# Order of VectorE's work around turn 0, the split of the last chunk, square roots on ScalarE, and pairs added on GpSimd

## The edit

Six things change. (1) Five units instead of six are prepared ahead of turn 0; unit 5 moves into turn 0, and the plan of the others moves up by one unit. (2) The last chunk's first quarter becomes one full turn instead of two half turns, so there are 39 turns instead of 40. (3) Three of the four inverse square roots are no longer found by bits and three refinements on VectorE, but by a square root on ScalarE, a reciprocal and one refinement on VectorE; the first pair of row tiles is standardised on ScalarE. (4) For the last row tile GpSimd adds pairs of products, and TensorE sums 32 instead of 64. (5) In the first projections the last quarter of the contraction is done job by job. (6) The moments of the second norm's first half move behind the last turn, and some steps of VectorE and ScalarE change places.

```diff
@@ -83,9 +83,11 @@
 
 
 BOTH = ((0, HALF_ROWS), (HALF_ROWS, TB))
-STEPS = ([(0, lo, hi) for lo, hi in BOTH] + [(c, 0, TB) for c in range(1, CHUNKS - 1)] +
-         [(CHUNKS - 1, lo, hi) for lo, hi in BOTH])
-TURNS = [(c, nt, lo, hi) for c, lo, hi in STEPS for nt in range(NT)]
+HALF_TURNS_FROM = 1
+TURNS = ([(0, nt, lo, hi) for lo, hi in BOTH for nt in range(NT)] +
+         [(c, nt, 0, TB) for c in range(1, CHUNKS - 1) for nt in range(NT)] +
+         [(CHUNKS - 1, nt, 0, TB) for nt in range(HALF_TURNS_FROM)] +
+         [(CHUNKS - 1, nt, lo, hi) for lo, hi in BOTH for nt in range(HALF_TURNS_FROM, NT)])
 LAST = len(TURNS)
...
@@ -97,6 +99,12 @@
 def last_turn(chunk, row=None):
 
     return max(t for t, (c, _, lo, hi) in enumerate(TURNS) if c == chunk and (row is None or lo <= row < hi))
+
+
+def turn_that_held(turn):
+
+    _, nt, lo, hi = TURNS[turn]
+    return max((t for t in range(turn) if TURNS[t][1] == nt and TURNS[t][2] < hi and lo < TURNS[t][3]), default=-1)
 
 
...
@@ -381,7 +391,15 @@
                 to, of_queries, of_keys = difference_operands(u, pool_queries)
                 nc.gpsimd.tensor_tensor(to, of_queries, of_keys, ALU.subtract).then_inc(dif_ready_pool, 1)
 
-            steps = {"rows_bias": rows_bias, "product": product, "dif": difference}
+            def fold(rt):
+
+                half, quarter = divmod(rt, 2)
+                pool.wait_ge(prod_ready, products_by(False, (rt + 1) * TT))
+                pool.wait_ge(prod_ready_pool, products_by(True, (rt + 1) * TT))
+                both = prod[half][:, quarter * KT:(quarter + 1) * KT, :, :, :].rearrange("p h (two g) t d -> p two h (g t d)", two=2)
+                nc.gpsimd.tensor_tensor(both[:, 0], both[:, 0], both[:, 1], ALU.add).then_inc(folded, 1)
+
+            steps = {"rows_bias": rows_bias, "product": product, "dif": difference, "fold": fold}
             for step, n in POOL_ORDER:
                 steps[step](n)
 
@@ -461,6 +479,17 @@
                 nc.scalar.activation(zbuf[:, t % 2, lo:hi], zbuf[:, t % 2, lo:hi], ACT.Tanh,
                                      scale=GELU_C / G_SCALE).then_inc(tanh_ready, 1)
 
+            def deviation(half, norm):
+
+                act.wait_ge(variance_ready, 1 if norm == 1 else 2 + half)
+                nc.scalar.activation(stat[:, 44 + 2 * half:46 + 2 * half], stat[:, 32 + 2 * half:34 + 2 * half], ACT.Sqrt,
+                                     scale=-1.0).then_inc(deviation_ready, 1)
+
+            def standardise_x1(rt):
+                act.wait_ge(x1_shift_ready, 1)
+                nc.scalar.activation(rows[:, rt, :], rows[:, rt, :], ACT.Identity, bias=stat[:, 52 + rt:53 + rt],
+                                     scale=stat[:, 36 + rt:37 + rt]).then_inc(x1_ready, 1)
+
             def standardise(rt):
                 act.wait_ge(shift_ready, rt // 2 + 1)
@@ -469,7 +498,7 @@
             def inter_high(t):
                 _, nt, lo, hi = TURNS[t]
                 act.wait_ge(inter_ready, t + 1)
-                ge(act, down_ready, downs_before(t - NT + 1))
+                ge(act, down_ready, downs_before(turn_that_held(t) + 1))
                 nc.scalar.activation(inter[:, nt, 0, lo:hi], inter32[:, t % 2, lo:hi], ACT.Copy).then_inc(inter_hi, 1)
 
             for k in range(KT):
...
@@ -496,8 +525,11 @@
                 inter_high(t)
                 for u in units[:-1]:
                     weight_high(u)
-            for rt in (0, 1, 3):
+            deviation(0, 2)
+            for rt in (0, 1):
                 standardise(rt)
+            deviation(1, 2)
+            standardise(3)
 
 
@@ -649,11 +681,39 @@
                 dve.wait_ge(att_ready, rt + 1)
                 moments(rt, row_bank[rt], SCORE_SCALE)
 
+            def of_half(base, half):
+                return stat[:, base + 2 * half:base + 2 * half + 2]
+
+            def moment_of(half, which):
+                return stat[:, 24:32].rearrange("p (t two) -> p t two", two=2)[:, 2 * half:2 * half + 2, which]
+
+            def variance(half):
+
+                nc.vector.tensor_scalar(of_half(32, half), moment_of(half, 1), LN_EPS, -4.0, ALU.add,
+                                        ALU.mult).then_inc(variance_ready, 1)
+
+            def refined_root(half, norm):
+
+                y, t, v4 = of_half(36, half), of_half(40, half), of_half(32, half)
+                dve.wait_ge(deviation_ready, 1 if norm == 1 else 2 + half)
+                own.done(nc.vector.reciprocal(y, of_half(44, half)))
+                own.done(nc.vector.tensor_tensor(t, y, y, ALU.mult))
+                own.done(nc.vector.tensor_tensor(t, t, v4, ALU.mult))
+                own.done(nc.vector.scalar_tensor_tensor(y, t, 3.0, y, ALU.add, ALU.mult))
+
+            def shift(half):
+                return nc.vector.scalar_tensor_tensor(of_half(52, half), moment_of(half, 0), -1.0, of_half(36, half),
+                                                      ALU.mult, ALU.mult)
+
             def first_norm(half):
-                inverse_root(half)
-                for rt in (2 * half, 2 * half + 1):
-                    own.wait(but=1 - rt % 2)
-                    standardise(rt).then_inc(x1_ready, 1)
+                if half == 0:
+                    refined_root(0, 1)
+                    shift(0).then_inc(x1_shift_ready, 1)
+                else:
+                    inverse_root(1)
+                    for rt in (2, 3):
+                        own.wait(but=1 - rt % 2)
+                        standardise(rt).then_inc(x1_ready, 1)
 
             def add_ffn(half):
 
@@ -678,13 +738,8 @@
 
             def second_norm(half):
 
-
-                inverse_root(half)
-                own.wait()
-                first = 2 * half
-                mean = stat[:, 24:32].rearrange("p (t two) -> p t two", two=2)[:, first:first + 2, 0]
-                nc.vector.scalar_tensor_tensor(stat[:, 52 + first:54 + first], mean, -1.0, stat[:, 36 + first:38 + first],
-                                               ALU.mult, ALU.mult).then_inc(shift_ready, 1)
+                refined_root(half, 2)
+                shift(half).then_inc(shift_ready, 1)
                 if half == 1:
                     standardise(2).then_inc(out_ready, 1)
 
...
@@ -790,6 +845,8 @@
                 for kt in range(KT):
                     pe.wait_ge(x_hi, kt + 1)
                     pe.wait_ge(wqkv_hi, part * KT + kt + 1)
+                    if kt == KT - 1:
+                        break
                     for a, b in ((0, 0), (1, 0), (0, 1)):
                         if a == 1:
                             pe.wait_ge(wqkv_lo, part * KT + kt + 1)
@@ -797,10 +854,18 @@
                             pe.wait_ge(x_lo, kt + 1)
                         for k in JOBS_OF[part]:
                             col = (k - JOBS_OF[part].start) * P
-                            last = nc.tensor.matmul(job[k], wqkv[:, part, a, kt, col:col + P], xt[:, b, kt, :],
-                                                    start=(kt == 0 and a + b == 0), stop=(kt == KT - 1 and b == 1))
-                            if kt == KT - 1 and b == 1:
-                                last.then_inc(job_ready, 1)
+                            nc.tensor.matmul(job[k], wqkv[:, part, a, kt, col:col + P], xt[:, b, kt, :],
+                                             start=(kt == 0 and a + b == 0), stop=False)
+                for k in JOBS_OF[part]:
+                    col = (k - JOBS_OF[part].start) * P
+                    for a, b in ((0, 0), (0, 1), (1, 0)):
+                        if b == 1:
+                            pe.wait_ge(x_lo, KT)
+                        if a == 1:
+                            pe.wait_ge(wqkv_lo, (part + 1) * KT)
+                        last = nc.tensor.matmul(job[k], wqkv[:, part, a, KT - 1, col:col + P], xt[:, b, KT - 1, :],
+                                                start=False, stop=a == 1)
+                    last.then_inc(job_ready, 1)
 
             def project_values(pair):
                 if pair == 0:
@@ -864,14 +929,18 @@
                     pe.wait_ge(norm_ready, 2)
                 if rt == 3:
                     pe.wait_ge(dif_ready, differences_by_vector(UNITS))
-                ge(pe, prod_ready, products_by(False, (rt + 1) * TT))
-                ge(pe, prod_ready_pool, products_by(True, (rt + 1) * TT))
+                if rt in FOLDED_ROWS:
+                    pe.wait_ge(folded, FOLDED_ROWS.index(rt) + 1)
+                else:
+                    ge(pe, prod_ready, products_by(False, (rt + 1) * TT))
+                    ge(pe, prod_ready_pool, products_by(True, (rt + 1) * TT))
+                terms = KV_HEADS // 2 if rt in FOLDED_ROWS else KV_HEADS
                 for h in range(KT):
-                    for g in range(KV_HEADS):
+                    for g in range(terms):
                         last = nc.tensor.matmul(
                             row_bank[rt].rearrange("p (k h j) -> p k h j", k=KT, h=KT)[:, :, h, :],
```

(40 more changed lines are left out.)

## The computation

```python
def attn(x, Wq, bq, Wk, bk, Wv, bv, Wo, bo, R):          # x: 2 x 2048 x 512, 16 heads, 8 kv heads, D = 32
    q, k, v = x @ Wq.T + bq, x @ Wk.T + bk, x @ Wv.T + bv   # by head; q, k rotated (rotary)
    def feats(u):
        p = einsum('...d,ed->...e', u / max(norm(u), 1e-6), R)
        return concat([sin(p), cos(p)]) / sqrt(32)
    kv = einsum('bhsf,bhsd->bsfd', feats(k), v)             # a sum over heads, for each token
    return einsum('bhsf,bsfd->bhsd', feats(q), kv).reshape(b, s, 512) @ Wo.T + bo
def ffn(x, gate, up, down):                                 # packed 4-bit codes, scales by 32; 4096 wide
    gate, up = x @ dequant(gate).T, x @ dequant(up).T
    return (gelu_tanh(gate) * up) @ dequant(down).T
x = layernorm(x + attn(x))
x = layernorm(x + ffn(x))
```

## Baseline

| | before |
|---|---|
| device time, median of 3 runs | 380.87 us (369.28, 381.14, 380.87) |
| profiled execution: its time, and its span | 367.26 us, 365.5 us (cores 361.6 to 365.5) |
| TensorE busy | 341.4 us, 93% |
| VectorE busy | 317.8 us, 87% |
| ScalarE busy | 175.2 us, 48% |
| GpSimd busy | 27.6 us, 8% |
| scaling of one unit, VectorE, line 720 (x48) | 1216 ns each |
| low half of one unit, VectorE, line 731 (x18 in the largest group) | 1218 ns each |
| full product of a turn, VectorE, line 766 (x40, halves among them) | 584 ns each |

### One profiled run, no edit

One profiled execution on the slowest core, in us unless ns is written; L12 is line 12 of the kernel. 1 busy time (PEld: TensorE's weight loads), 2 busy tenths in 40 slices (PEclk: granted clock), 3 DMA queues, 4 the chain that ended last, 5 costly groups with the idle time before them and its releaser, 6 DMA issues.

```text
span 365.5 us, 5274 instructions; the slowest of 8 cores (361.6 to 365.5 us)
## 1 busy us (share of the span) xinstructions
PE 341.4 (93%) x1888; PEld 195.0 (53%) x1888; DVE 317.8 (87%) x667; ACT 175.2 (48%) x273; POOL 27.6 (8%) x21
## 2 busy tenths in 40 slices
PE   4999999999799999999999999999999999878990
PEld 1459499696577644444444444444444444545750
DVE  1399998999887989999999999999999999995576
ACT  2476829034325544654445545445554446532322
POOL 1401864300000000000000000000000000000000
PEclk9999999999989999999999999999999999996997
DMA  7994000024201334232332333314331232300003
GB/s 156 285 279 145 24 7 2 0 65 138 59 2 48 106 106 117 86 119 85 116 115 59 116 117 115 109 63 117 114 113 66 112 115 72 117 15 2 0 2 116
DMA packets 17546, 32.87 MB, mean 90 GB/s; under 512 B 1904, under 2 KB 2288, under 8 KB 17392
## 3 DMA queue, kind: packets, MB, share of 16 engines
q1 hardware_dynamic: 17520, 32.53, 29.9%
HBM read 31.48 MB, written 1.05 MB: 89 GB/s over the span
## 4 chain that ended last, share of the span: by engine, by line
PE 64%; DVE 23%; issue 6%; ACT 4%; DMA 1%; DVEq 0%; ACTq 0%
PE bank L897 38%; PE bank L907 17%; PE bank L800 5%; DVE weights L720 2%; PE bank L852 2%; DVE weights L731 2%; DVE zone_c L762 1%; PE bank L812 1%; DMA zone_a<-xblk 1%; DVE zone_a L731 1%; DVE zone_d L590 1%; DVE fp_bits L713 1%; DVE zone_c L766 1%; DVE bank L597 1%; PE bank L824 1%
## 5 line engine op out<-in xcount | busy, mean ns | idle before, releaser
L897 PE MATMUL bank<-x_transposed,zone_a 128*128 128x512 f16 (+1 forms) x384 | 67.5, 335 | 5.6 <-DVE zone_c L766 5.5
L897 PE MATMUL bank<-x_transposed,weights 128*128 128x256 f16 (+1 forms) x384 | 66.5, 332 | 2.7 <-DVE zone_c L766 2.7
L473 ACT ACTIVATE zone_d<-zone_c 128x512 f16<-128x512 f32 (+1 forms) x40 | 21.8, 545 | 84.0 <-DVE zone_c L766 84.0
L720 DVE SCALAR_TENSOR_TENSOR weights<-fp_bits,scale_ring 128x1024 f32<-128x1024 fp8e5 x48 | 58.4, 1216 | 0.2
L897 PEld LDWEIGHTS bank<-x_transposed,zone_a 128*128 128x128 f16 x384 | 38.5, 101 | 34.0 <-DVE zone_a L731 4.3
L897 PEld LDWEIGHTS bank<-x_transposed,weights 128*128 128x128 f16 x384 | 38.2, 100 | 30.2 <-issue 3.6
L897 PE MATMUL bank<-x_transposed,zone_b 128*128 128x512 f16 x192 | 42.7, 379 | 0.0
L449 ACT ACTIVATE weights<-weights 128x1024 f16<-128x1024 f32 x18 | 19.0, 1054 | 31.1 <-DVE weights L720 31.1
L907 PE MATMUL bank<-zone_a,zone_d 128*128 128x512 f16 x144 | 33.8, 383 | 0.0
L907 PE MATMUL bank<-weights,zone_d 128*128 128x512 f16 x144 | 33.7, 379 | 0.0
L755 DVE SCALAR_TENSOR_TENSOR zone_c<-zone_c,bank 128x512 f32<-128x512 f32 (+1 forms) x40 | 23.0, 576 | 12.1 <-ACT zone_c L455 12.0
(11 more groups left out here) (91 smaller groups left out, 447.2 us busy)
## 6 DMA issues: line engine op xcount, KB each, us to landing
code_ring<-codes SPq DMA_DIRECT2D x48, 256.0 KB, 3.0
scale_ring<-scales SPq DMA_DIRECT2D x48, 256.0 KB, 2.7
zone_a<-wqkv SPq DMA_DIRECT2D x8, 256.0 KB, 9.4
zone_a<-xblk SPq DMA_DIRECT2D x4, 256.0 KB, 8.7
rows<-x_rows SPq DMA_DIRECT2D x1, 1024.0 KB, 16.7
wo_rows<-wo SPq DMA_DIRECT2D x1, 1024.0 KB, 18.5
out<-rows SPq DMA_DIRECT2D x4, 256.0 KB, 2.0
rotary_table<-table SPq DMA_DIRECT2D x1, 512.0 KB, 8.5
```

Source lines behind the costliest of these rows:

```text
L473: nc.scalar.activation(inter[:, nt, 0, lo:hi], inter32[:, t % 2, lo:hi], ACT.Copy).then_inc(inter_hi, 1)
L720: nc.vector.scalar_tensor_tensor(by_nibble(two(W32, u, UW)), by_nibble(two(BITS, u, UW).bitcast(F8)), FP4_BITS * FFN_SCALE, two(SCL, u, UC ...
L897: last = nc.tensor.matmul(ps[:, lo:hi], hidden_weight(c, m, kt, a, nt), xt[:, h, kt, lo:hi], start=(kt == 0 and a + h == 0), stop=(kt == K ...
```

## Forecast, written ahead of the run

TensorE, busy in 93% of the span, was taken to bound the kernel, stopping where VectorE is late. Start 5, last chunk 8 and tail 1 sum to 14 us off 369.28 us, so 355 us, range 349 to 369 us.

## Timing with the edit

The edit saved 2.7% of the run time.

The kernel with the change takes 0.9733 of the time of the kernel before (95% interval 0.9677 to 0.9788). Its times were 358.5, 359.0 and 360.13 us, against 368.87 and 369.28 us before in the same comparison; that is about 9.9 us less (0.0267 of 369.1), where 14 us were forecast. The medians over all executions (359.56 and 375.07 us) also hold executions in which a die ran at a lower clock, so the ratio, and all that follows, uses undisturbed executions and undisturbed cores alone.

The account below looks back on a forecast made before the run.

Parts of the forecast that it names:

- the start: Ahead of and in the first feed-forward turns: 5 us off, 4 us kept after turn 1 gives some back, 1 us from earlier squares.
- Turn 0 would start 5 us sooner, and turn 2 at the full clock: Ahead of the feed-forward turns: unit 5 moved, shorter root, ScalarE standardising; turn 0 about 5 us sooner, turn 2's 4.45 us slowed.
- earlier squares in the first projections: In the first projections: squares done earlier were counted as 1 us saved.
- Nearly all of 8 us at the last chunk would go: Turns 32 and 33: waits of 1.67 and 3.80 us and a 5.28 us stretch; one unit left in full turn 32.
- The middle would keep its length: Between start and last chunk: VectorE waits only 0.64 us in 15.58 us for two turns, so the length stays.
- The folding of pairs would let TensorE keep up: Ahead of turn 0: folding pairs halves the 64 products that take 7.31 us, freeing 3.6 us of TensorE.
- The tail would save 1 us: In the tail at the end: the shorter roots save about 1 us.
- The way to a slower time, ScalarE on the path by its table loads: Both norms: table loads, hand-overs; VectorE never catches up unit 5's 3.5 us; about 378 us, slower by over 2% 0.04.

## Review

### Why the prediction was right in its direction and too large

The kernel got faster, as forecast, by 9.9 us and not by 14. The main cause is the end of the feed-forward part: counted from VectorE's last product of the attention on the same core, VectorE ends its last weight unit (one of 48 blocks of weights that it unpacks) 256.6 us later where it was 261.1 us, and TensorE then has 20.3 us left behind that unit instead of 25.4 us. Together TensorE's last matmul comes 9.6 us sooner (276.9 against 286.5 us). Of the 5.1 us less behind the last unit, 3.9 are the half turn that the full turn (the last chunk's first quarter as one turn of 512 rows instead of two of 256) took forward: five stretches of gate and up products came behind that unit, and now four. The rest goes with the clock and differs by core: before, the stretch behind a wait of 3.80 us took 5.28 us on core 0, where the last matmul came 26.2 us behind the last unit, and 2.78 us on cores 2 and 6, where it came 23.3 us behind. (On these two the difference to 20.3 is 3.0 us and not 3.9: before, TensorE began its next turn 0.9 us behind the unit's end, and after, it first has 1.9 us of down products in hand.) After the change every such stretch takes 2.78 us, on every core.

The step that failed is the start: 5 us were forecast to last from there, and 1.3 us did. Work of VectorE that was moved behind turn 0 still lay ahead of turn 8, and the weight unit that it does early for the end's sake had to be done there too.

All in us from the end of VectorE's last product, medians of undisturbed cores; the last column is from the last matmul to the end of the span:

| kernel | turn 0 starts | turn 8 starts (VectorE) | last unit ends | last matmul ends | tail |
|---|---|---|---|---|---|
| before | 29.8 | 63.9 | 261.1 | 286.5 | 9.7 |
| the change | 25.2 | 62.6 | 256.6 | 276.9 | 8.5 |
| before, with the full turn alone | 29.8 | 64.0 | 262.8 | 284.7 | 9.9 |
| before, with the plan one unit ahead alone | 29.8 | 66.1 | 259.3 | 283.9 | 9.7 |
| the change, without the full turn | 25.2 | 62.5 | 255.6 | 280.3 | 8.5 |
| the change, with the plan of before | 25.2 | 60.9 | 259.5 | 279.6 | 8.5 |
| the change, with unit 5 ahead of turn 0 | 28.6 | 64.4 | 258.4 | 278.7 | 8.5 |
| the change, without GpSimd's pairs | 25.5 | 63.2 | 257.1 | 277.4 | 8.5 |

- **What the parts are worth.** Taken away one at a time, the full turn costs 3.4 us, the plan of units moved up by one 2.7 us, unit 5 behind turn 0's start 1.8 us and the pairs of products that GpSimd adds 0.5 us of TensorE's last matmul. These need not add up to the 9.6 us, as the full turn was worth 3.4 us in the change and 1.8 us alone. Something is left for the shorter work ahead of turn 0: with unit 5 put back there, turn 0 still started 1.2 us sooner than before (28.6 against 29.8). That part, the shorter roots and the rows that ScalarE standardises, was not run by itself.
- **Turn 0 would start 5 us sooner, and turn 2 at the full clock: right.** It starts 4.5 us sooner (25.24 against 29.76), and turn 2 takes 2.78 us instead of 4.45.
- **The start would keep 4 us of that, and 1 us would come from earlier squares in the first projections: this step failed.** At turn 8 VectorE is only 1.3 us sooner. The windows from VectorE's last product to turn 0, and from there to turn 8, show where the rest went: on core 0 before, on core 5 of the change, and on core 0 of the change with the plan of units as before (columns: stretch, length, then TensorE, its weight loads, VectorE, ScalarE and GpSimd busy with counts, granted clock, share of DMA, GB/s):

```profile
68.33:98.09 29.76, 28.95 (x204) 23.36 (x202) 28.43 (x74) 10.46 (x14) 0.00 (x0) 1.00 0.31 80
98.09:132.32 34.23, 32.31 (x217) 22.25 (x218) 28.46 (x82) 15.89 (x36) 0.00 (x0) 0.95 0.19 55
```

```profile
67.59:92.83 25.24, 23.55 (x158) 18.30 (x157) 23.91 (x54) 11.17 (x16) 4.52 (x1) 1.00 0.27 84
92.83:130.15 37.32, 33.79 (x237) 22.77 (x235) 34.41 (x94) 18.32 (x39) 0.00 (x0) 1.00 0.24 72
```

```profile
67.82:93.04 25.22, 23.54 (x158) 18.29 (x157) 23.89 (x54) 11.23 (x16) 4.52 (x1) 1.00 0.30 84
93.04:128.67 35.63, 32.65 (x232) 22.42 (x230) 31.43 (x87) 16.92 (x37) 0.00 (x0) 1.00 0.25 61
```

- Turn 0 starts 4.5 us sooner because VectorE has 4.5 us less to do ahead of it (28.43 to 23.91 us), but most of that work only moved. Up to turn 8 VectorE was busy for 56.9 us before and is busy for 58.3 us after, and only its idle time is shorter, 4.2 us instead of 7.1. It was filled there with one more weight unit: by the start of turn 8 it has done unit 10, which before came in turn 8. With the plan of before in the changed kernel VectorE is busy for 55.3 us, and turn 8 starts 3.0 us sooner than before, nearer to the 4 us forecast; but from turn 8 to the last matmul it then takes 218.7 us, with the unit done early 214.3 us, and before it was 222.1 us (medians of what each core took). So the forecast counted twice: it took the start's gain nearly whole, and also the end's gain, which the start had to pay for. The 1.7 us that the unit costs at turn 8 bring back 4.4 us behind it. Of the 5 us, 1.7 went to that unit, 1.0 was not there to keep, and the 1.0 us of the earlier squares was not seen.
- **Nearly all of 8 us at the last chunk would go: right in size, 7.8 us** from turn 8 to the last matmul (222.1 to 214.3; by core from 6.1 us, where the clock had not fallen before, to 9.0 us on core 0). The count of units behind it was not: the forecast gave the first two half turns of that chunk three units, and on core 0 two whole ones and the low half of a third fell behind their start, where the change has one and the low half of a second. Neither part brings the 8 us alone. With the full turn alone the kernel took 369.67 us against 370.09: two units still lay in that turn, VectorE ended its last one 1.7 us later, and TensorE waited 2.77 us. Without the full turn TensorE waited 2.41 us, and 24.7 us of its own work lay behind VectorE's last unit (280.3 - 255.6) where the change has 20.3; a half turn, 3.9 us from one start to the next, is most of that.
- **The middle would keep its length: right.** From the start of turn 8 to that of turn 32, VectorE takes 186.7 us before (core 0, 63.98 to 250.72 behind the last product) and 186.4 us after (core 5, 62.56 to 248.97).
- **The folding of pairs would let TensorE keep up: not needed.** It brought the end of TensorE's projection forward by 1.6 to 2.1 us, not 3.6, as the last projection then waited 1.2 to 1.7 us for ScalarE's copy. It also held VectorE up for 1.1 to 1.2 us in one operation. Without it the kernel took 357.35 and 358.07 us, no more than with it.
- **The tail would save 1 us: right, 1.2 us** (9.7 to 8.5). Every kernel with the changed norm has the shorter tail; which of its steps saves what was not run apart.
- **The way to a slower time, ScalarE on the path by its table loads, did not come.** On core 5 of the change the load stands where ScalarE waits anyway, and VectorE waits 0.27 us for each of the two square roots in the last norm, as the timelines of ScalarE and VectorE show:

```profile
63.62 1.28 ACT L485 ACT_TABLE_LOAD   x1
72.26 0.21 ACT L485 ACTIVATE misc<-misc 128x2 f32<-128x2 f32 x1 [7.36 <-DVE misc L692]
...
342.05 1.28 ACT L485 ACT_TABLE_LOAD   x1
```

```profile
348.42 0.17 DVE L699 RECIPROCAL misc<-misc 128x2 f32<-128x2 f32 x1 [0.27 <-ACT misc L485]
```

  The Trainium skill, "ScalarE: Activation LUTs", section "What ACT_TABLE_LOAD costs", gives about 1283 ns for a load; the trace agrees, with 1.28 us.
- **What is left.** From VectorE's last product to the end the sum is 9.6 + 1.2 = 10.8 us, while the median span of the cores fell by 9.7 us (363.6 to 353.95). About 0.9 us of it is not seen in the span, as the median of VectorE's last product lies at 68.5 us after and at 67.6 us before. On the cores it lies from 67.0 to 69.3 us before and from 67.1 to 71.3 us after, so no gain of the reordered first projections can be read there, and none was isolated.

### What to carry to other kernels

Where a side engine feeds the main one with pieces, look at when it ends its last piece and how much main-engine work is then still to come: a piece done early in the idle time of the start is paid back at the end, and main-engine work belongs beside the last pieces, not behind them. Gains at the start and at the end of such a pipeline are not independent: count the side engine's pieces at each marker before adding them. Judge the stages on one core from a common event, when whole cores are shifted by some microseconds.

### What the hardware showed that was not expected

- An operation of VectorE on two elements was held for the rest of GpSimd's addition. On all eight cores it took 1.23 to 1.38 us instead of 0.17 us, and it ended within 0.05 us of GpSimd's end. The addition and the statistics of the row tile just ahead of it, which ran beside GpSimd's addition too, took their usual 0.68 to 0.70 us. The Trainium skill, "SBUF — State Buffer", section "SBUF: two separate sides", says that GpSimd and VectorE's operations in a two-port mode, or with two inputs from SBUF, share a port pair as an exclusive lock: the one that starts first has it for its whole instruction, and the other is blocked. The trace agrees for this operation, which ended with GpSimd's; in which mode it ran no profile here shows.
- On one core of eight TensorE's clock fell without an idle stretch ahead of it. The windows of core 7 after the change:

```profile
10.00:20.00 10.00, 10.00 (x43) 4.01 (x42) 4.58 (x11) 4.71 (x9) 2.19 (x2) 1.00 0.91 261
20.00:25.00 5.00, 5.00 (x33) 3.38 (x31) 5.00 (x9) 4.29 (x7) 0.00 (x0) 1.00 0.73 200
25.00:30.00 5.00, 4.86 (x30) 4.72 (x28) 4.86 (x10) 1.83 (x2) 0.00 (x0) 0.66 1.01 332
30.00:35.00 5.00, 5.00 (x25) 4.41 (x25) 4.53 (x9) 3.19 (x4) 0.00 (x0) 0.50 0.47 174
```

  TensorE was busy for all of the 15 us up to 25 us and for 4.86 of the next 5, and the granted clock fell from 1.00 to 0.50, the lower of its two levels (1.2 GHz), within 48 fp32 products of the directions. They took 8.96 us on this core, as its timeline shows:

```profile
24.14 8.96 PE L917 MATMUL bank<-misc,zone_b 128*128 128x64 f32 x48
```

  and 5.57 us on each of the seven others, as on core 0:

```profile
24.71 5.57 PE L917 MATMUL bank<-misc,zone_b 128*128 128x64 f32 x48
```

  VectorE's last product came at 71.3 us on core 7, where the seven others had it at 67.1 to 69.9 us, and this core set the span of 356.7 us. What set it off was not tried.
- The same wait cost the clock on some cores and not on others. Before the change TensorE waited 3.80 us at the same place of the last chunk on all eight cores, and the 24 matmuls behind that wait took 5.28 us on three cores, 4.1 to 4.2 us on three, and 2.78 us on two. Core 0, of the first kind, was granted 0.50 from 330 to 335 us; core 2, of the last kind, was granted 1.00 from 320 to 340 us:

```profile
329.59 2.78 PE L897 MATMUL bank<-x_transposed,zone_a 128*128 128x256 f16 x24 [3.80 <-DVE zone_c L766]
```
